# Scatter of a finished tile listed one tile later on GpSimd, with one more buffer of input rows

## The diff under test

GpSimd's slot s scattered tile s-4; now it scatters tile s-5, and the one tile that is left is scattered after the last slot. The ring of input rows has 10 buffers for 9. The lead of the loads was 9 // 2 = 4 and is written as 4. The other engines' lists are unchanged, and so is the ring of o_row.

```diff
 LAG, H_LAG = 4, 2
+OUT_LAG = 1
 STEPS = BATCH * KV
-X_RING, O_RING = 9, 4
-LEAD = X_RING // 2
+X_RING, O_RING = 10, 4
+LEAD = 4
...
             def slot(s):
 
-                m = s - LAG
-                if m >= 0:
-                    pool.wait_ge(o_ready, m + 1)
-                    pool.indirect_dma_start(rows_out[tile_part(m)],
-                                            bass.IndirectOffsetOnAxis(ap=xs[m % X_RING][:, D:DW].bitcast(i32), axis=0), o_row[m % O_RING][:, :], None).then_inc(o_stored[m % O_RING], 16)
+                if s >= LAG + OUT_LAG:
+                    out_rows(s - LAG - OUT_LAG)
+
+            def out_rows(m):
+
+                pool.wait_ge(o_ready, m + 1)
+                pool.indirect_dma_start(rows_out[tile_part(m)], bass.IndirectOffsetOnAxis(ap=xs[m % X_RING][:, D:DW].bitcast(i32), axis=0),
+                                        o_row[m % O_RING][:, :], None).then_inc(o_stored[m % O_RING], 16)
...
                 elif part == "slot":
                     slot(*a)
+                    if a[0] == NSLOT + LAG - 1:
+                        for m in range(NSLOT - OUT_LAG, NSLOT):
+                            out_rows(m)
```

## What the kernel has to compute

```python
xn = _layernorm(x, axis=-1)
x = x + attn(xn, w_q, w_k, w_v, w_o) + ffn(xn, Wr, br, W1, b1, W2, b2, gamma, beta)

# attn: 16 heads of 8, 4 key/value heads, causal
q, k = rope(rms_norm(xn @ w_q)), rope(rms_norm(xn @ w_k))
scores = tanh(q @ k.T / sqrt(8) / 50) * 50          # masked causally
y = softmax(scores) @ (xn @ w_v) @ w_o

# ffn: 8 experts, 128 -> 512 -> 128, the 2 best of each token
logits = xn @ Wr.T + br
top_v, top_i = top_k(logits, 2)
h = relu(xn @ W1[e].T + b1[e]);  o = h @ W2[e].T + b2[e]
tgt2 = sum over the two experts of softmax(top_v) * o
ffn = layer_norm(xn + tgt2, gamma, beta)
```

## The kernel as it stood

| | |
|---|---|
| median of 3 runs | 926.38 us (921.59 to 926.41) |
| the profiled execution | 923.47 us, span 921.7 us |
| busy: TensorE, ScalarE, VectorE, GpSimd | 753.6, 759.5, 705.1, 472.7 us |
| granted TensorE clock, mean | 0.937 |
| chain that ended last | PE 32%, DVE 24%, POOL 17%, ACT 15%, issue 7%, DMA 3%, SPq 2% |

### One profiled run, no edit

How to read it: one execution, slowest core, us unless ns; L and a number is a source line. 1 busy time by engine, 2 the same in 40 slices (tenths; PEclk the granted TensorE clock), 3 DMA queues, 4 the chain that set the end, 5 groups by cost and what they waited for, 6 DMA issues and landing times.

```text
span 921.7 us, 20704 instructions
## 1 busy us (share of the span) xinstructions
PE 753.6 (82%) x7023; PEld 526.4 (57%) x7024; DVE 705.1 (76%) x2067; ACT 759.5 (82%) x1068; POOL 472.7 (51%) x629
## 2 busy tenths in 40 slices
PE   3565589888798779998899999899999898985653
PEld 2423256656565557775676676667677676753221
DVE  6799968868467576787978689695767889879686
ACT  2297768678798769898898999999999898987990
POOL 1038842458888874353566667665443534434220
PEclk9978889899999989999999999999999899998885
DMA  6991143436555556555677767676667667650221
GB/s 164 355 304 63 39 124 90 127 106 170 145 158 159 149 162 181 165 167 154 173 198 202 202 185 202 197 202 190 196 199 208 198 181 222 196 163 10 69 70 44
DMA packets 110520, 149.51 MB, mean 162 GB/s; under 512 B 15744, under 2 KB 60928, under 8 KB 110416
## 3 DMA queue, kind: packets, MB, share of 16 engines
q1 hardware_dynamic: 101552, 129.95, 49.9%
q0 software_dynamic: 8864, 18.24, 5.6%
HBM read 115.68 MB, written 37.19 MB: 166 GB/s over the span
## 4 chain that ended last, share of the span: by engine, by line
PE 32%; DVE 24%; POOL 17%; ACT 15%; issue 7%; DMA 3%; SPq 2%; DVEq 0%; POOLq 0%
POOL rows_in L599 10%; PE ps_y L715 7%; ACT probs L626 6%; PE ps_hid L848 6%; PE ps_misc L836 6%; ACT probs L634 5%; POOL probs L576 4%; PE ps_score L700 3%; ACT hT L660 3%; POOL rows_out L607 3%; PE ps_misc L775 2%; PE ps_misc L723 2%; DVE xn_half L1219 2%; DVE xn_half L1224 2%; PE ps_misc L830 2%
## 5 line engine op out<-in xcount | busy, mean ns | idle before, releaser
L626 ACT ACTIVATE probs<-ps_score 128x1024 f32<-128x1024 f32 x320 | 323.0, 1056 | 57.8 <-PE ps_score L700 57.5
L634 ACT ACTIVATE probs<-probs 128x2048 f32<-128x2048 f32 (+1 forms) x128 | 302.6, 2364 | 2.0
L576 POOL TENSOR_SCALAR_AFFINE_SELECT probs<-probs 128x512 f32<-128x512 f32 (+1 forms) x320 | 181.3, 591 | 239.3 <-ACT probs L634 238.4
L660 ACT ACTIVATE hT<-ps_hid,w_t 128x128 f32<-128x128 f32 x596 | 173.7, 397 | 61.1 <-PE ps_hid L848 60.6
L607 POOL DMA_INDIRECT rows_out<-o_row,xs x149 | 153.2, 1028 | 135.1 <-DVE o_row L1175 112.0
L715 PE MATMUL ps_y<-probs,v_aug 128*32 128x512 f32 (+3 forms) x2048 | 179.0, 471 | 28.0 <-POOL probs L576 28.0
L848 PE MATMUL ps_hid<-xsT,w_t 128*128 128x128 f32 x1192 | 164.9, 283 | 11.8 <-DMA w_t<-w_b 10.4
L836 PE MATMUL ps_misc<-w_t,hT 128*128 128x128 f32 x1192 | 163.4, 282 | 4.4 <-DVE o_row L1171 3.9
L848 PEld LDWEIGHTS ps_hid<-xsT,w_t 128*128 128x128 f32 x1192 | 151.2, 199 | 13.8 <-DMA w_t<-w_b 11.6
L836 PEld LDWEIGHTS ps_misc<-w_t,hT 128*128 128x128 f32 x1192 | 155.4, 202 | 5.8 <-DVE o_row L1171 4.4
L700 PE MATMUL ps_score<-qT,kT 64*128 64x512 bf16 (+3 forms) x1024 | 116.2, 310 | 44.8 <-ACT probs L626 41.3
(11 more groups left out here) (125 smaller groups left out, 859.8 us busy)
## 6 DMA issues: line engine op xcount, KB each, us to landing
w_t<-w_b SPq DMA_DIRECT2D x149, 320.0 KB, 3.5
w_t<-w_b SPq DMA_DIRECT2D x149, 258.0 KB, 3.3
rows_in<-w_t SPq DMA_DIRECT2D x38, 258.0 KB, 4.0
xs<-rows_in SPq DMA_DIRECT2D x149, 64.5 KB, 2.9
space<-rows_out SPq DMA_DIRECT2D x16, 512.0 KB, 4.9
x_res<-in_x SPq DMA_DIRECT2D x16, 256.0 KB, 4.0
out<-xn_half SPq DMA_DIRECT2D x16, 256.0 KB, 2.5
rows_out<-o_row,xs POOLq DMA_INDIRECT x149
```

What stands on the lines that cost most here:

```text
L576: nc.gpsimd.affine_select(out=part, in_=part, compare_op=ALU.is_ge, fill=0.0, base=0, pattern=[[0, n] for n in part.shape[1:-1]] + [[1, P] ...
L626: nc.scalar.activation(probs[g % 2][:, k * SLOT:(k + 1) * SLOT], ps_score[(SLOTS * g + k) % 2][:, :], ACT.Tanh, scale=1.0 / (CAP * HD ** 0 ...
L634: nc.scalar.activation(v, v, ACT.Exp, scale=CAP).then_inc(exp_done, 1)
L660: last = nc.scalar.activation(hT[m % T_RING][:, c * P:(c + 1) * P], ps_hid[:, c * P:(c + 1) * P], ACT.Relu, bias=w1_t[m % W_RING][:, F + c ...
```

## Expected

Path mostly GpSimd and TensorE until about 440 us, later ScalarE and VectorE. Terms 1.3 + 1.9 = 3.2 us off the 926.4 us median gave 923 us, range 915 to 930 us.

## On the chip

Change in run time: -0.43%.

In the first comparison the kernel with the change took 920.96 us against 924.71 us before (medians of 20 runs each; ratio 0.9957, 95% interval 0.9942 to 0.9973). In a later one, of 12 runs against 23, it took 922.03 against 925.11 us (0.9975, 0.9956 to 0.9994). It is faster by 0.25 to 0.43%, 2 to 4 us. The profiled execution took 921.0 us with a span of 919.3 us.

What follows compares the result with a forecast made beforehand.

Steps and rivals of the forecast that it cites:

- main step: On GpSimd's list, most of the 112.0 us standing for o_row goes, but most is waited again for ScalarE's exp.
- the loads of rows keep their place behind the stores: Tile s+4's load waited for the store of s-5, now s-6, both issued at slot s-1 of GpSimd's list.
- weights would so come sooner: Stores mostly leave earlier, so SyncE, waiting 242.8 us for them, issues weights sooner; TensorE loses 10.4 us to late weights.
- 1.3 us from one scatter that moves behind the last one into rows_in: Between 196 and 335 us, in GpSimd's chain, one store moves behind the last rows_in scatter, saving about 1.3 us.
- a tenth of TensorE's 38.4 us of waits for masks and weights, half of it kept, 1.9 us: Guessed share of TensorE's stalls (28.0 us masks, 10.4 us weights) hanging on o_row waits; half given back, 1.9 us gained.
- The counter-case, VectorE standing for the store of four tiles ago: VectorE's o_row rewrite waits for a store issued one slot later; 40 tiles at 0.2 us give 934 us; slower 0.16.

## Looking back

### Why the prediction was right, and where a step of it was not

The forecast was 923 us, within 0.5% of before; 920.96 us (first comparison) and 922.03 us (second) were measured, 0.43% and 0.25% less. Its main step, that little of the removed wait lies on the path, holds. Neither of the two terms of its 3.2 us is borne out by the traces, and the gain that they show was not foreseen. That the sum lies beside the measured 2 to 4 us is luck.

- **Main cause of the small outcome: the wait that the change removes was not on the path.** The forecast said that most of GpSimd's 112.0 us of standing for o_row would go and be waited elsewhere. It fell to 30.9 us, and of the 81.1 us, 67.3 came back as waiting for ScalarE's exp (238.4 to 305.7 us). TensorE's wait for masks was 28.0 us before and 28.3 and 25.6 us in two traces of the change.
- **The forecast that the loads of rows keep their place behind the stores** holds, and it is the condition of the whole change. With the later scatter and the old ring of nine input buffers the kernel took 939.50 us, 13 to 15 us more than before, TensorE waiting 31.2 us for weights. The tenth buffer pays that back and little more: in both traces of the change the loads still wait 212.6 to 214.1 us for stores (242.8 before). The forecast that weights would so come sooner finds no gain: late weights cost 8.7 and 10.7 us, against 10.4 us before.
- **Wrong: 1.3 us from one scatter that moves behind the last one into rows_in.** A shift of the whole list moves one scatter out of a stretch at its end and one in at its start: from the first scatter into rows_in of the second part (196 us before) to the last one 24 scatters of o_row lie between in both traces, and the stretch took 139.30 us where it took 139.03 us. This term is zero. (The stretch was not all GpSimd's own work either: from 246 to 256 us the chain ran through TensorE.)
- **Not borne out: a tenth of TensorE's 38.4 us of waits for masks and weights, half of it kept, 1.9 us.** These sums are 38.4 us before and 37.0 and 36.3 us in two traces of the change, a fall of about that size. But the wait for masks alone differs by as much between three kernels with the scatter in its old place (26.1 to 28.7 us), so the traces can't tell this term from nothing. It had no mechanism, only a share that was guessed. Freed loads would have gained: the tenth buffer alone, without the later scatter, took 922.92 us (0.9975) and cut late weights to 5.0 us.
- **The counter-case, VectorE standing for the store of four tiles ago,** showed as a wait but a small one: 1.3 and 4.4 us. It becomes large with one more tile of delay and four output rows: 37.6 us. That kernel took 922.91 us (0.9973), still no slower than before; what of its time hangs on this wait was not isolated.
- **Not foreseen: where GpSimd's masks fall against VectorE's work.** Near the last scatter, between 832 and 850 us, the chain that ended last is VectorE's. Before, two of its instructions there ran beside masks of GpSimd and took 1.78 and 2.87 us; with the change the masks came one scatter earlier or behind them, and they took 0.88 and 0.49 us. Over that stretch VectorE took 18.1 to 18.5 us in four traces with the scatter in its old place and 16.7 to 17.2 us in six with a later one, some 1 us less on the path. This is the one gain that goes by the place of the scatter in every trace. No kernel with only the last scatters moved was run.
- **Luck of the clock:** near the end eight matmuls of the output projection took 2.07 us before, at a granted clock of 0.50, and 1.16 us in the first trace of the change, at 1.00. The exp behind them came 1.06 us sooner after the one ahead of it. In the second trace of the change they took 2.07 us again.

Does the later scatter gain by itself? The change against before says so: the loads wait for the same place of GpSimd's list in both, late weights cost about the same, and both comparisons lie clear of 1. How much is less sure. With freed loads, three kernels with the scatter in its old place took 922.92, 922.96 and 922.61 us (0.9975 to 0.9978), one with it a tile later 920.56 us (0.9960) and one with it two tiles later 919.68 us (0.9955), 1.4 to 2.1 us less by the ratios, but the intervals of the single kernels, some 0.2% each way, overlap. The theory that it gains through TensorE's wait for masks falls: that wait is 26.1 to 28.7 us in the three and 30.9 and 25.9 us in the two. It was lowest, 20.5 and 18.3 us, in the two slowest kernels with a later scatter (939.50 and 922.91 us).

On the price of a scatter, the Trainium skill (DMA: Bandwidth & Descriptors, section SWDGE vs HWDGE vs iDMA) says that GpSimd works out the descriptors of its DMAs in software. By that, a scatter holds GpSimd wherever it is listed. The trace agrees: 151.2 us for 149 scatters after, 153.2 us before; moving one changes what GpSimd waits for, not what it works.

### What to carry to other kernels

Idle time of an engine ahead of an instruction is worth only what the next wait of that engine doesn't take back: look at the wait behind it (here the exp, 238 us) before counting it. When a release of a buffer is moved later, give every ring that waits for that release one more buffer for each place it moves: without the tenth buffer of input rows this change would have cost 13 to 15 us, and with the scatter two tiles later and no more output rows VectorE stood 37.6 us for them. A shift of a whole list by one place is zero in a stretch that is bound by that list: count what enters as well as what leaves. And a shift on GpSimd can pay or cost on VectorE: look at which of its instructions run beside GpSimd's.

### What the runs showed of the hardware that was not expected

GpSimd's masks slow VectorE's instructions that run beside them. The cast of 128x640 float32 to bf16 that stands in the main path near the end runs 16 times in the trace before. The eight with no mask beside them took 0.49 us each; of the eight that met masks one took 0.49 us and seven took 0.58 to 2.87 us. It cuts both ways: the five masks took 2.54 us beside that one long cast and 3.72 us beside several shorter instructions of VectorE.

The clock decides microseconds in the tail. The same eight matmuls of the output projection, before (first fence, timeline) and with the change (second):

```profile
883.96 2.07 PE L739 MATMUL ps_misc<-w_out,yT 128*128 128x128 f32 x8
```

```profile
881.86 1.16 PE L746 MATMUL ps_misc<-w_out,yT 128*128 128x128 f32 x8
```

The stretches around them, with busy time of PE, PEld, DVE, ACT, POOL and then the granted clock, DMA share and GB/s; before, then with the change:

```profile
878.00:881.00 3.00, 0.82 (x10) 0.32 (x14) 2.93 (x8) 2.97 (x4) 1.79 (x3) 1.00 0.64 196
881.00:883.00 2.00, 1.34 (x8) 0.05 (x7) 1.79 (x13) 2.00 (x2) 0.47 (x2) 0.61 0.00 0
883.00:886.00 3.00, 2.58 (x16) 1.95 (x17) 1.71 (x8) 2.97 (x4) 0.53 (x1) 0.50 0.00 0
```

```profile
881.00:884.00 3.00, 2.47 (x28) 1.63 (x32) 2.59 (x17) 2.97 (x4) 0.64 (x2) 1.00 0.00 0
```

Before, TensorE was busy 0.82 of 3.00 us, then its granted clock fell to 0.50, the lower of its two levels (1.2 GHz), and the matmuls took 2.07 us in place of 1.16 us. With the change they ran at 1.00 (2.4 GHz). This is a matter of position: in the second trace of the change they took 2.07 us again. Over all ten traces the step from the 126th to the 127th exp, whose scores TensorE computes behind them, took 4.6 us in the four where they took 1.16 us and 5.7 to 6.1 us in the six where they took 2.07 us; all four have a later scatter, but two more with a later scatter do not have the gain. The Trainium skill (TensorE: Matmul & The Clock Gate, Part 1) gives the same two rates and says that an idling TensorE is throttled; the trace agrees, with 0.82 us busy of 3.00 ahead of the fall.
